# Adding a window mask to attention scores: VectorE add in place of a TensorE product, and an earlier copy of the queries

## The chip, the core and the metric

The kernel runs on one core of a Trainium2 chip. A core has TensorE (PE, with its weight loads PEld), VectorE (DVE), ScalarE (ACT) and GpSimd (POOL), and SyncE (SP), which issues most DMAs. The metric is the device time of one execution in microseconds.

## The reference, cut to what matters

A block of a vision-language model: four residual layers over x of 16 tiles of 128 x 1024. The change touches the third layer, a windowed cross-attention with 8 heads of 16 channels. Each position attends to the 16 keys around it.

```python
q = _pointwise(Wq, bq, x)            # 128 channels x 1024 positions
k = _pointwise(Wk, bk, cond)         # padded by 8 and 7 positions, as v is
k_win = k[:, :, idx].reshape(B, H, hd, T, W)      # idx: 16 positions around each t
dots = jnp.einsum('bhdt,bhdtw->bhtw', qh, k_win) * scale
attn = jax.nn.softmax(dots, axis=-1)
out = jnp.einsum('bhtw,bhdtw->bhdt', attn, v_win)
```

## The kernel before, in words

The kernel has two halves. The first holds the layers one to three: a channel cross-attention (stage a, with the layer norm a), a quantised gated FFN (stages b and d), and the windowed attention (stages d, c and e). The second half, an FFN with experts, starts when the first has ended; the change doesn't touch it.

The first half is a software pipeline. `steps` runs 20 steps (16 tiles plus a lag of 4). In step i five tiles are in work: a = i, b = i - 1, d = i - 2, c = i - 3, e = i - 4, each at another stage. From i = 4 to i = 15 all five are there. Every step has eight slots s = 0 to 7, and each engine runs its own hand-written list of work by slot, with semaphores between the engines. Each engine works in order.

The windowed attention of tile c has 8 blocks of 128 positions. For a block TensorE (`scores`, L787) multiplies four groups of 32 queries with the 47 keys that their windows span, for all 8 heads at once: 8 x 47 = 376 columns, in float32. The keys lie in `kz`, one copy per head with the other heads' channels set to zero; GpSimd makes it (`masks`, L412), 16 products a tile. Of the 47 columns only 16 belong to a query's window. The others get -1e30 from `band` (bf16, 128 x 376): L797 opens the bank with a product of the identity and `band`, and L801 adds the scores to it. There are two banks, `sbank[:, j % 2]`.

VectorE then takes the maximum of each head (L672, into `top`), subtracts it (L682, into `shifted`, by a view of `top` broadcast over the columns), ScalarE takes the exponential (L547, `probs`), VectorE transposes in 32 x 32 pieces (L699, `probsT`), and TensorE multiplies with the values (L945, `pvbank`, here called the pv group) from `vbd`, a rearranged copy of the values `vt` that eight SP DMAs fetch for each pair of blocks. VectorE divides by the sum (L665, L675, `pvn`) and transposes (L690, `oc`).

The slots are shifted against each other: in slot s TensorE does the scores of block s + 1 (blocks 0 and 1 in slot 0) and the pv group of block s - 2, VectorE the maximum and the subtract of block s, the normalisation (L665, L675, L690) of block s - 3 and the transpose L699 of block s - 1, ScalarE the exponential of block s. A negative block is one of the tile before.

Other work of a step that the prediction names, by slot:

- GpSimd, in order: xs of tile b (L427 twice, `xsg` and `xsu`, after the normalisation of b), mean of a, x2 (L432, waits for `y_read`), masks 0 to 2 of the first half of the keys, the query weights (L378 waits for `var_c`, then L381), masks 3 to 7, moments of a (L404 to L410), prod (L450), masks 0 to 3 of the second half, inter (L460), xsi (L463), mean of b (L385), two masks, moments of b (L389 to L395), two masks.
- VectorE: maxima of xsi, of xsg and of xsu (L705, L715 in slots 0, 1 and 2), x3o (L746, slot 3), the dequantised y (L750, slot 4, signals `y_read`), the statistics of c (L647 to L653, slot 5), x1 (L757), gact and uact (L760, L764, slot 6), silu (L769, slot 7).
- ScalarE in slot 7: the exponential of block 7, the copy of the values (L610), the sum of b (L508), the query bias and the query copy `qsb` (L623, L628), the square of b (L513), the normalisation of a (L498). The normalisation of b (L519) opens the next step.
- TensorE in slot 7: the query projection from `wqs` and x2 (needs x1 of tile a), half of the values' projection, a pv group. In slot 0: the padding product (L817, L818, waits for the values' copy), then `scores(0)`, which waits for the query copy. The projection of the keys (slot 4) waits for x3o, the context product of tile a (slot 5) for `y_read`.

Of the kernel before, what the change touches and what calls it, by code (L numbers as in the profile page):

```python
# [76 lines left out]
def flamingo(nc, x, ctx_in, ctxT_in, g_xattn, g_ffn, gate_t, s_gate, up_t, s_up, down_t, s_down, inv_gate, inv_up,  # L77
# [12 lines left out]
    with ExitStack() as outer:  # L90
# [25 lines left out]
        with ExitStack() as ctx:  # L116
# [133 lines left out]
            def psum(name, shape, dt=F32):  # L250
# [39 lines left out]
                gu_read tanh_done xsi_scale xsi_rounded qi_ready qiT_done qiT_copied y_done x2_ready  # L290
                wqs_ready qbias_ready q_done q_copied k_done k_copied kz0_ready kz1_ready v_done vt_ready vbd0_in vbd1_in s_done
                shifted_ready probs_ready probsT_ready pv_done pv_read oc_ready o_done x3_ready x3_stored
# [186 lines left out]
            def _(act):  # L479
# [42 lines left out]
                def step(i, p, turn):  # L522
# [7 lines left out]
                    for s in range(NB):  # L530
# [70 lines left out]
                        if E and s == 5:  # L601
                            act.wait_ge(S["x3_ready"], e + 1)
                            act.dma_start(x3_dram[e], x3o[:]).then_inc(S["x3_stored"], 16)
                        if DD and s in (6, 7):
                            n = s - 6
                            act.wait_ge(S["v_done"], 3 * d + n + 1)
                            if C:
                                for q in range(2):
                                    act.wait_ge(S[f"vbd{q}_in"], 128 * (2 * c + 1 + n))
                            act.activation(vt[:, 4 * n:4 * n + 4, :, 0:HD],  # L610
                                           vbank.rearrange("p (j h d) -> p j h d", j=4, d=HD), ACT.Copy) \
                                .then_inc(S["vt_ready"], 1)
# [4 lines left out]
                        if A and s == 7:  # L617
                            sum_b(a, p)
                        if DD and s == 7:
                            act.wait_ge(S["q_done"], d + 1)  # L620
                            if positive(d):
                                act.wait_ge(S["q_copied"], d)
                            act.activation(qbias, sbank[:, 0, QC:QC + 1], ACT.Identity, bias=bqc[:],  # L623
                                           scale=-HD ** -0.5).then_inc(S["qbias_ready"], 1)
                            act.wait_ge(S["qbias_ready"], d + 1)
                            if C:
                                act.wait_ge(S["s_done"], (c + 1) * NB)
                            act.activation(qsb[:], big1[:], ACT.Identity, bias=qbias, scale=HD ** -0.5) \  # L628
                                .then_inc(S["q_copied"], 1)
                        if A and s == 7:  # L630
                            square_b(a, p)
                        if s == 7 and live(a + 1, T):
                            normalise_a(a + 1, 1 - p)

# [3 lines left out]
            def _(dve):  # L638
                oa, ob, od, oc_ = (Order(S[f"order_{g}"]) for g in "abdc")
                om = [Order(S[f"order_m{g}"]) for g in "abc"]  # L640
# [14 lines left out]
                def step(i, p, turn):  # L655
                    (a, b, d, c, e), (A, B, DD, C, E) = tiles_of(i)
                    for order, t in ((oa, a), (ob, b), (od, d), (oc_, c)):
                        order.tile(t)
                    for s in range(NB):
# [7 lines left out]
                        if C:  # L667
# [3 lines left out]
                            sj = sbank[:, s % 2, 0:HEADS * SPAN].rearrange("p (h w) -> p h w", h=HEADS)  # L671
                            dve.tensor_reduce(top[s % 2][:], sj, AX.X, ALU.max).then_inc(oc_.sem, oc_.up())  # L672
                        if normal:
# [4 lines left out]
                        if C:  # L678
                            dve.wait_ge(oc_.sem, oc_.count())
                            if positive(n - 1):  # L680
                                dve.wait_ge(S["probs_ready"], n - 1)
                            dve.tensor_tensor(shifted[s % 2][:], sj,  # L682
                                              top[s % 2][:].unsqueeze(2).broadcast_to([P, HEADS, SPAN]), ALU.subtract) \
                                .then_inc(S["shifted_ready"], 1)
# [90 lines left out]
            def _(pe):  # L775
# [11 lines left out]
                def scores(j, c):  # L787
# [7 lines left out]
                    if positive(n - 1):  # L795
                        pe.wait_ge(S["shifted_ready"], n - 1)
                    pe.matmul(sbank[:, j % 2, 0:HEADS * SPAN], identb[:], band[:].rearrange("p h w -> p (h w)"),  # L797
                              start=True, stop=False, skip_group_check=True)
                    for u in range(4):
                        t0 = P * j + SUB * u  # L800
                        ins = pe.matmul(sbank[SUB * u:SUB * u + SUB, j % 2, 0:HEADS * SPAN], qsb[:, t0:t0 + SUB],  # L801
                                        kz[:, :, t0:t0 + SPAN], start=False, stop=True, skip_group_check=True)
                    ins.then_inc(S["s_done"], 1)

                def step(i, p, turn):
# [4 lines left out]
                    for s in range(NB):  # L810
# [98 lines left out]
                        if DD and s == 7:  # L909
                            pe.wait_ge(S["wqs_ready"], d + 1)  # L910
                            if C:
                                pe.wait_ge(S["shifted_ready"], c * NB + NB - 1)
                            pe.matmul(sbank[:, 0, QC:QC + 1], wqs[:], sc[:, 12:13], start=True, stop=True)
# [560 lines left out]
```

## Time and profile before

| | |
|---|---|
| median of 3 runs | 1636.63 us (1635.73 to 1642.53) |
| the profiled execution | 1640.27 us |
| its span, first to last instruction | 1638.2 us |
| mean granted TensorE clock | 0.948 of full |
| PE busy, share of the span | 1472.4 us, 90% |
| DVE | 726.6 us, 44% |
| ACT | 584.9 us, 36% |
| POOL | 471.7 us, 29% |

The shares are means over both halves. The first half ends near 720 us. Matmuls are pipelined and their ends are modelled, so a busy TensorE isn't one at its peak. A clock of 1.00 stands for 2.4 GHz, 0.50 for 1.2 GHz.

### The profile page before, as it was taken

How to read it: one execution, taken by the hardware profiler on the slowest of the kernel's cores; microseconds unless marked ns; L12 is line 12 of the kernel's file. 1: busy time of each engine (PE TensorE's matmuls, PEld its weight loads, DVE VectorE, ACT ScalarE, POOL GpSimd, SP SyncE). 2: the span in 40 equal slices, each digit the busy share in tenths (PEclk: the TensorE clock that was granted, in tenths of full speed). 3: DMA queues.
4: the chain of work that ended last, by engine and by line, in shares of the span. 5: the costliest groups of instructions: out<-in, count | busy, mean ns of one | idle time of the engine just before them, and what ended most of it. 6: DMA issues, size and time to landing. Idle time of an engine off the chain costs nothing.

```text
span 1638.2 us, 33086 instructions
## 1 busy us (share of the span) xinstructions
PE 1472.4 (90%) x13380; PEld 923.2 (56%) x13490; DVE 726.6 (44%) x1590; ACT 584.9 (36%) x863; POOL 471.7 (29%) x619
## 2 busy tenths in 40 slices
PE   6578998999999897837999999999999999999995
PEld 3344455445555443315667676666676666666762
DVE  1236777777777776555443131131231311312202
ACT  1466666666666664222541211212112121021110
POOL 1157665556667664301210000000000000000100
PEclk9679999999999999867999999999999999999997
DMA  9323333333333222144641002011010020110101
GB/s 356 116 77 93 93 96 97 97 106 100 108 100 120 81 57 59 48 144 143 205 155 53 27 0 77 0 38 38 0 64 13 6 71 0 38 38 0 52 1 39
DMA packets 94845, 123.11 MB, mean 75 GB/s; under 512 B 13328, under 2 KB 71696, under 8 KB 94736
## 3 DMA queue, kind: packets, MB, share of 16 engines
q1 hardware_dynamic: 86672, 99.76, 19.5%
q10 hardware_dynamic: 8064, 21.85, 3.5%
q8 instruction: 75, 1.23, 0.3%
q14 instruction: 34, 0.28, 0.1%
HBM read 84.86 MB, written 18.87 MB: 63 GB/s over the span
## 4 chain that ended last, share of the span: by engine, by line
PE 46%; DMA 3%; DVE 3%; ACT 2%; issue 1%; POOL 0%; POOLq 0%; DVEq 0%; SPq 0%; ACTq 0%
PE ub L1389 23%; PE yb L1406 21%; PE xbank L1349 1%; DMA x_tiles<-in_up_w 1%; DMA inv_up_or_beta<-in_up_w 1%; PE lb L1369 1%; DVE down_lo L1232 1%; DMA inv_gate_or_gamma<-in_up_w 1%; DVE xT L1225 0%; ACT hT L1168 0%; DVE st L1193 0%; DVE hT L1265 0%; ACT hf L1164 0%; ACT rl L1160 0%; DMA inv_up_or_beta<-in_ln_beta 0%
## 5 line engine op out<-in xcount | busy, mean ns | idle before, releaser
L1265 DVE TENSOR_TENSOR hT<-hf,hT 128x512 bf16<-128x512 f32 x80 | 59.7, 747 | 538.7 <-ACT hT L1168 538.7
L1389 PE MATMUL ub<-xT,up_hi 128*128 128x256 bf16 x2048 | 254.9, 273 | 0.0
L1406 PE MATMUL yb<-down_hi,hT 128*128 128x512 bf16 x961 | 242.0, 379 | 3.3
L1389 PEld LDWEIGHTS ub<-xT,up_hi 128*128 128x128 bf16 x2048 | 200.4, 98 | 36.8
L1160 ACT ACTIVATE rl<-ub 128x512 f32<-128x512 f32 x64 | 38.1, 595 | 450.3 <-PE ub L1389 450.3
L414 POOL TENSOR_SCALAR kz<-kp,headmask 128x528 f32<-128x528 f32 (+1 forms) x256 | 180.9, 725 | 0.2 <-POOL kz L414 0.2
L1406 PEld LDWEIGHTS yb<-down_hi,hT 128*128 128x128 bf16 x1024 | 99.0, 98 | 103.7
L1389 PE MATMUL ub<-xT,up_lo 128*128 128x256 bf16 x1024 | 132.7, 273 | 0.0
L1406 PE MATMUL yb<-down_lo,hT 128*128 128x512 bf16 x512 | 131.4, 379 | 0.0
L945 PE MATMUL pvbank<-vbd,probsT 128*32 128x68 f32 x4096 | 98.5, 236 | 31.3 <-DMA vbd<-vt 15.7
L801 PE MATMUL sbank<-kz,qsb 128*32 128x376 f32 x1024 | 119.9, 543 | 0.0
L945 PEld LDWEIGHTS pvbank<-vbd,probsT 128*32 128x32 f32 x4096 | 78.3, 114 | 67.8 <-issue 49.8
L1168 ACT ACTIVATE hT<-hf 128x512 bf16<-128x512 f32 x80 | 50.3, 629 | 165.6 <-DVE hf L1257 163.1
L1389 PEld LDWEIGHTS ub<-xT,up_lo 128*128 128x128 bf16 x1024 | 100.2, 98 | 11.6
L1100 POOL TENSOR_TENSOR st<-st,neg_half 128x1 f32<-128x1 f32 x16 | 8.8, 547 | 314.2 <-DVE st L1198 314.2
L547 ACT ACTIVATE probs<-shifted 128x376 f32<-128x376 f32 x128 | 65.5, 512 | 92.7 <-DVE shifted L682 92.7
L1096 POOL TENSOR_TENSOR st<-st,neg_half 128x1 f32<-128x1 f32 x16 | 9.7, 605 | 287.3 <-DVE st L1198 287.3
L672 DVE TENSOR_REDUCE top<-sbank 128x8 f32<-128x376 f32 x128 | 64.6, 504 | 51.8 <-PE sbank L801 51.8
L699 DVE STREAM_TRANSPOSE probsT<-probs 128x512 f32<-128x512 f32 x128 | 85.7, 670 | 2.4 <-ACT probs L547 2.4
L1406 PEld LDWEIGHTS yb<-down_lo,hT 128*128 128x128 bf16 x512 | 50.1, 98 | 60.4
L1106 POOL TENSOR_TENSOR x_tiles<-x_tiles,inv_up_or_beta 128x1024 f32<-128x1024 f32 x16 | 37.5, 2346 | 151.3 <-DMA x_tiles<-x_scratch 134.2
L682 DVE TENSOR_TENSOR shifted<-sbank,top 128x376 f32<-128x376 f32 x128 | 69.1, 540 | 0.1
(209 smaller groups left out, 2318.5 us busy)
## 6 DMA issues: line engine op xcount, KB each, us to landing
vbd<-vt SPq DMA_DIRECT2D x512, 34.0 KB, 1.9
x_tiles<-x_scratch SPq DMA_DIRECT2D x32, 512.0 KB, 3.4
x_tiles<-in_x SPq DMA_DIRECT2D x16, 512.0 KB, 3.9
ctxa<-in_ctx SPq DMA_DIRECT2D x16, 512.0 KB, 5.1
ctxT<-in_ctxT SPq DMA_DIRECT2D x16, 512.0 KB, 4.3
ctxc<-in_ctx SPq DMA_DIRECT2D x16, 512.0 KB, 3.5
x_scratch<-x3o ACTq DMA_DIRECT2D x16, 512.0 KB, 3.0
out<-x_tiles ACTq DMA_DIRECT2D x16, 512.0 KB, 2.7
```

What stands on the lines that cost most here:

```text
L414: pool.tensor_scalar(kz[:, h, lo:hi], kp[:, lo:hi], headmask[:, h:h + 1], 1.0, ALU.mult, ALU.mult) \
L547: act.activation(probs[s % 2][:, :, 0:SPAN], shifted[s % 2][:], ACT.Exp) \
L672: dve.tensor_reduce(top[s % 2][:], sj, AX.X, ALU.max).then_inc(oc_.sem, oc_.up())
L682: dve.tensor_tensor(shifted[s % 2][:], sj, top[s % 2][:].unsqueeze(2).broadcast_to([P, HEADS, SPAN]), ALU.subtract) \
L699: dve.transpose(probsT[q][:].rearrange("p h k t -> p (h k t)"), probs[q][:].rearrange("p h w -> p (h w)")).then_inc(S["probsT_ready"], 1)
L801: ins = pe.matmul(sbank[SUB * u:SUB * u + SUB, j % 2, 0:HEADS * SPAN], qsb[:, t0:t0 + SUB], kz[:, :, t0:t0 + SPAN], start=False, stop=True ...
L945: ins = pe.matmul(pvbank[SUB * (h % 4):SUB * (h % 4) + SUB, o:o + 4 * (HD + 1)], probsT[q][:, h, k, :], vbd[j // 2 % 2][:, j % 2, k, :, h, :],
L1160: act.activation(rl[:], ub[:, s, :], ACT.Relu).then_inc(S["relu_done"], 1)
L1168: act.activation(hT[s][:, 0, :], hf[:], ACT.Copy).then_inc(S["hid_hi"], 1)
L1265: dve.tensor_tensor(hT[s][:, 1, :], hf[:], hT[s][:, 0, :], ALU.subtract).then_inc(S["hid_lo"], 1)
L1389: ins = pe.matmul(ub[:, c % 2, W2 * b:W2 * b + W2], w[wa][:, k, c0 + P * b:c0 + P * b + P], xT[xa][:, k, :], start=(q == 0 and k == 0), st ...
L1406: ins = pe.matmul(yb[:, j, HALF * h:HALF * h + HALF], hT[c % 2][:, xa, W2 * b + P * j:W2 * b + P * j + P], w[wa][:, k0 + b, HALF * h:HALF ...
```

## The change

The product with the identity goes. VectorE adds `band` while it moves the scores from PSUM to `shifted`; the maximum is then taken from `shifted`, and the subtract works on `shifted` in place. The two new semaphores are `banded` (after the add) and `top_ready` (after the maximum, in place of the counter `oc_`). TensorE waits for `banded` of the block two before, instead of `shifted_ready`. The wait for the exponential of two blocks before moves from the subtract to the add. On ScalarE the query bias and copy move ahead of the values' copy in slot 7, and the normalisation of a moves ahead of the square of b.

```diff
@@ ScalarE, step, slot 7 @@
+                        if DD and s == 7:
+                            act.wait_ge(S["q_done"], d + 1)
+                            if positive(d):
+                                act.wait_ge(S["q_copied"], d)
+                            act.activation(qbias, sbank[:, 0, QC:QC + 1], ACT.Identity, bias=bqc[:],
+                                           scale=-HD ** -0.5).then_inc(S["qbias_ready"], 1)
+                            act.wait_ge(S["qbias_ready"], d + 1)
+                            if C:
+                                act.wait_ge(S["s_done"], (c + 1) * NB)
+                            act.activation(qsb[:], big1[:], ACT.Identity, bias=qbias, scale=HD ** -0.5) \
+                                .then_inc(S["q_copied"], 1)
                         if DD and s in (6, 7):
                             n = s - 6
                             act.wait_ge(S["v_done"], 3 * d + n + 1)
...
                         if A and s == 7:
                             sum_b(a, p)
-                        if DD and s == 7:
...
+                        if s == 7 and live(a + 1, T):
+                            normalise_a(a + 1, 1 - p)
                         if A and s == 7:
                             square_b(a, p)
-                        if s == 7 and live(a + 1, T):
-                            normalise_a(a + 1, 1 - p)
@@ VectorE, step @@
                             dve.wait_ge(S["s_done"], n + 1)
                             sj = sbank[:, s % 2, 0:HEADS * SPAN].rearrange("p (h w) -> p h w", h=HEADS)
-                            dve.tensor_reduce(top[s % 2][:], sj, AX.X, ALU.max).then_inc(oc_.sem, oc_.up())
+
+                            if positive(n - 1):
+                                dve.wait_ge(S["probs_ready"], n - 1)
+                            dve.tensor_tensor(shifted[s % 2][:], sj, band[:], ALU.add).then_inc(S["banded"], 1)
+                            dve.wait_ge(S["banded"], n + 1)
+                            dve.tensor_reduce(top[s % 2][:], shifted[s % 2][:], AX.X, ALU.max).then_inc(S["top_ready"], 1)
...
                         if C:
-                            dve.wait_ge(oc_.sem, oc_.count())
-                            if positive(n - 1):
-                                dve.wait_ge(S["probs_ready"], n - 1)
-                            dve.tensor_tensor(shifted[s % 2][:], sj,
+                            dve.wait_ge(S["top_ready"], n + 1)
+                            dve.tensor_tensor(shifted[s % 2][:], shifted[s % 2][:],
                                               top[s % 2][:].unsqueeze(2).broadcast_to([P, HEADS, SPAN]), ALU.subtract) \
                                 .then_inc(S["shifted_ready"], 1)
@@ TensorE, scores @@
                     if positive(n - 1):
-                        pe.wait_ge(S["shifted_ready"], n - 1)
-                    pe.matmul(sbank[:, j % 2, 0:HEADS * SPAN], identb[:], band[:].rearrange("p h w -> p (h w)"),
-                              start=True, stop=False, skip_group_check=True)
+                        pe.wait_ge(S["banded"], n - 1)
                     for u in range(4):
                         t0 = P * j + SUB * u
                         ins = pe.matmul(sbank[SUB * u:SUB * u + SUB, j % 2, 0:HEADS * SPAN], qsb[:, t0:t0 + SUB],
-                                        kz[:, :, t0:t0 + SPAN], start=False, stop=True, skip_group_check=True)
+                                        kz[:, :, t0:t0 + SPAN], start=True, stop=True, skip_group_check=True)
@@ TensorE, step, slot 7 @@
                             if C:
-                                pe.wait_ge(S["shifted_ready"], c * NB + NB - 1)
+                                pe.wait_ge(S["banded"], c * NB + NB - 1)
```

## Rows read from the trace of the kernel before

**Rows 1.** Busy time by stretch: start and end, length, engines (count), granted clock, DMA, GB/s

```profile
300.00:400.00 100.00, 91.40 (x1190) 50.82 (x1192) 75.12 (x191) 64.48 (x100) 68.81 (x98) 0.97 0.34 104
...
426.00:429.50 3.50, 3.50 (x50) 1.47 (x49) 3.43 (x12) 3.16 (x5) 3.24 (x7) 0.55 0.03 8
```

**Rows 2.** Waits from 127 to 680 us: total us, times, longest

```profile
PE sbank L797 <- ACT qsb L628: 23.6, 15, 1.7
```

**Rows 3.** Timeline of ScalarE: start, us, engine, line; the query copy of steps 3 and 16

```profile
161.32 1.11 ACT L628 ACTIVATE qsb<-big,small_a 128x1024 f32<-128x1024 f32 x1
...
643.72 1.11 ACT L628 ACTIVATE qsb<-big,small_a 128x1024 f32<-128x1024 f32 x1
```

**Rows 4.** Timeline of VectorE and GpSimd, one step; in brackets the idle time before

```profile
406.28 1.24 DVE L750 SCALAR_TENSOR_TENSOR x<-big,small_b,wsd 128x1024 f32<-128x1024 f32 x1
...
410.32 1.25 DVE L647 BATCH_NORM_STATS2 stats_c<-x 128x6 f32<-128x512 f32 x2
411.91 0.16 DVE L653 TENSOR_SCALAR stats_c<-stats_c 128x1 f32<-128x1 f32 x1
...
407.60 2.36 POOL L432 TENSOR_TENSOR x<-x 128x1024 f32<-128x1024 f32 x1 [0.92 <-DVE x L750]
...
412.15 0.55 POOL L378 TENSOR_TENSOR stats_c<-stats_c,neg_half 128x1 f32<-128x1 f32 x1
...
428.55 2.15 POOL L427 TENSOR_TENSOR xsg<-xb,inv_gate_or_gamma 128x1024 f32<-128x1024 bf16 x1
...
430.74 1.22 DVE L715 TENSOR_REDUCE small_b<-xsg 128x1 f32<-128x1024 f32 x1
...
435.62 0.19 DVE L665 RECIPROCAL rden<-pvbank 128x8 f32<-128x8 f32 x1
438.49 1.28 DVE L746 SCALAR_TENSOR_TENSOR x3o<-big,boc,x 128x1024 f32<-128x1024 f32 x1 [0.38 <-PE big L783]
440.91 0.21 DVE L665 RECIPROCAL rden<-pvbank 128x8 f32<-128x8 f32 x1 [1.13 <-PE pvbank L945]
442.92 1.24 DVE L750 SCALAR_TENSOR_TENSOR x<-big,small_b,wsd 128x1024 f32<-128x1024 f32 x1
```

**Rows 5.** Timeline of one block's slot on TensorE and VectorE

```profile
431.51 0.33 PE L797 MATMUL sbank<-band,identb 128*128 128x376 bf16 x1
...
431.77 0.84 PE L801 MATMUL sbank<-kz,qsb 128*32 128x376 f32 x8
...
431.98 0.50 DVE L672 TENSOR_REDUCE top<-sbank 128x8 f32<-128x376 f32 x1
...
432.60 0.54 DVE L682 TENSOR_TENSOR shifted<-sbank,top 128x376 f32<-128x376 f32 x1
433.05 0.30 DVE L690 STREAM_TRANSPOSE oc<-pvn 128x128 f32<-128x128 f32 x1
```

**Rows 6.** Timeline of ScalarE at the end of a step

```profile
421.70 0.60 ACT L610 ACTIVATE vt<-tbank 128x512 f32<-128x512 f32 x1 [1.16 <-PE tbank L931]
...
423.52 1.11 ACT L628 ACTIVATE qsb<-big,small_a 128x1024 f32<-128x1024 f32 x1
```

**Rows 7.** Groups of VectorE by shape: count, busy us, mean ns, idle before

```profile
L705 DVE TENSOR_REDUCE small_b<-gact 128x1 f32<-128x512 f32 x16 | 10.4, 649 | 3.5 <-POOL gact L463 3.5
```

**Rows 8.** Timeline in the second half; by line, shortest/median/longest ns

```profile
760.29 2.12 POOL L1113 TENSOR_TENSOR up_lo<-inv_up_or_beta,up_hi 128x1024 bf16<-128x1024 f32 x1 [25.62 <-ACT up_hi L1145]
760.77 2.20 DVE L1265 TENSOR_TENSOR hT<-hf,hT 128x512 bf16<-128x512 f32 x1 [2.42 <-ACT hT L1168]
...
L1265 DVE TENSOR_TENSOR hT<-hf,hT x80: 691/692/2207, 760.8 to 1609.7; 128x512 bf16<-128x512 f32 x80
...
L769 DVE SCALAR_TENSOR_TENSOR sig<-sig,uact x16: 654/921/1099, 92.0 to 642.0; 128x512 f32<-128x512 f32 x16
...
L414 POOL TENSOR_SCALAR kz<-kp,headmask x256: 683/704/1198, 113.8 to 679.7; 128x528 f32<-128x528 f32 x64, 128x512 f32<-128x512 f32 x64
...
L682 DVE TENSOR_TENSOR shifted<-sbank,top x128: 531/540/550, 125.8 to 706.6; 128x376 f32<-128x376 f32 x128
```

More of the change, by code:

```diff
@@ L290, in flamingo @@
                 gu_read tanh_done xsi_scale xsi_rounded qi_ready qiT_done qiT_copied y_done x2_ready
-                wqs_ready qbias_ready q_done q_copied k_done k_copied kz0_ready kz1_ready v_done vt_ready vbd0_in vbd1_in s_done
+                wqs_ready qbias_ready q_done q_copied k_done k_copied kz0_ready kz1_ready v_done vt_ready vbd0_in vbd1_in s_done banded top_ready
                 shifted_ready probs_ready probsT_ready pv_done pv_read oc_ready o_done x3_ready x3_stored
@@ L618, in step @@
                             sum_b(a, p)
-                        if DD and s == 7:
[L620 to L629, printed above, removed]
+                        if s == 7 and live(a + 1, T):
+                            normalise_a(a + 1, 1 - p)
                         if A and s == 7:
                             square_b(a, p)
-                        if s == 7 and live(a + 1, T):
-                            normalise_a(a + 1, 1 - p)
                 steps(T, LAG, step)
@@ L638, in _ @@
             def _(dve):
-                oa, ob, od, oc_ = (Order(S[f"order_{g}"]) for g in "abdc")
+                oa, ob, od = (Order(S[f"order_{g}"]) for g in "abd")
                 om = [Order(S[f"order_m{g}"]) for g in "abc"]
@@ L656, in step @@
                     (a, b, d, c, e), (A, B, DD, C, E) = tiles_of(i)
-                    for order, t in ((oa, a), (ob, b), (od, d), (oc_, c)):
+                    for order, t in ((oa, a), (ob, b), (od, d)):
                         order.tile(t)
```

## The prediction

> **What bounds the kernel now.** I read three views in this order. First the busy time by stretch: between 300 and 400 us TensorE is shown 91% busy, VectorE 75%, GpSimd 69% [rows 1], so TensorE looks like the limit, with the others not far off. Matmul ends are modelled, so that alone decides nothing. Second, the waits: TensorE's one long wait that recurs in every step is the first band product of a tile, which waits 1.71 us for the copy of the queries, 23.6 us in all [rows 2]. Third, the timeline of one step (one turn of the loop over i), followed as a ring, since what matters is which engine returns late to the same point.
>
> The starts of the query copy give the period: from 161.32 to 643.72 us there are 13 steps [rows 3], 482.4 us or 37.11 us each. I take the step from 406 to 444 us as the model; it lasts 442.92 - 406.28 = 36.64 us.
>
> The ring goes through two engines [rows 4]. VectorE ends L750 (y_read) at 406.28 + 1.24 = 407.52. GpSimd then works almost without a break: x2, eight key masks with the query weights between them, the moments of a, prod, eight more masks, inter, xsi, the moments of b, and xsg, which ends at 428.55 + 2.15 = 430.70. That is 23.18 us after y_read, and from 407.60 on GpSimd has no idle time of note. VectorE stands waiting for it: L715 starts at 430.74. From there VectorE needs 4.88 us to the reciprocal of block slot 3 (435.62), about 2.87 us to L746 (of which 0.38 us is a wait for TensorE), 1.28 us for L746, a wait of 1.13 us for TensorE, 2.01 us from 440.91 to L750, and 1.24 us for L750. Without the two waits this ring is 36.64 - 0.38 - 1.13 = 35.13 us. So TensorE sets the step today, but the GpSimd and VectorE ring lies only 1.5 us behind it, and 2.0 us behind the mean. A change that takes from TensorE and adds to VectorE must be summed on that second ring.
>
> **What is removed.** In each of 8 blocks the band product goes. Its start lies 0.26 us before the first score matmul (431.51 and 431.77) [rows 5]; the 0.33 us of its own overlap the next. That is 8 x 0.26 = 2.1 us of TensorE a step.
>
> **What moves.** ScalarE copies the values at 421.70, then sums b, and only then copies the queries at 423.52 [rows 6]. With the queries first, the copy needs only q_done and, in queue order, the exponential of block 7. In this step it could start some 1.7 us earlier, and the values' copy behind it 0.45 us later, which TensorE waits for before its padding product. The net is 1.71 - 0.45 = 1.3 us a step at best. Queued behind the query copy are the values' copy and the sum of b (some 0.6 us later); the tanh stays ahead. GpSimd asks for that sum only after xsi, so its delay is hidden; were that cover gone, it would cost those 0.6 us. The last square of b now comes after the normalisation of a and starts when its mean is there, about 0.2 us earlier than now. No DMA is issued by a moved step; SP and GpSimd queues keep their order. TensorE alone would so win 3.3 us a step.
>
> **What is added.** Per block VectorE gets one add over 128x376, reading PSUM and one SBUF tensor (band). Nearest row: the present subtract, same form, 0.54 us. It has a wait on its own end before the maximum, so nothing overlaps: 0.54 + 0.03 (an estimate: L715 starts 0.04 us after xsg, its releaser) = 0.57 us from start to start. The maximum now reads SBUF. From SBUF 512 elements take 649 ns [rows 7]; and 1024 take 1.22 us [rows 4], 1.1 ns an element; so 376 take 0.50 us, as from PSUM now [rows 5], and I take no gain. The subtract now has two SBUF inputs. The row for that is L1265, 512 elements in 0.69 us when undisturbed [rows 8], so 0.55 us for 376: +0.01. Sum: 0.58 us a block. Bounds: 0.45 us, if the add overlapped like the subtract today (432.60 to 433.05 [rows 5]), and 0.70 us, were the later operations slower by 0.06 us each. I take 0.58, as each piece has a near row. The Trainium skill ("VectorE: DVE Perf Modes", The TRN2 errata) gives VectorE a fixed cost of 58 cycles from SBUF and 120 from PSUM. By it maximum and subtract would each be 0.065 us cheaper and the time about 5 us lower; the rows here don't bear it out for the maximum.
>
> The waits on TensorE become looser: the bank is free after the add, not after the subtract. But the add and maximum stand ahead of pvn (L675), which TensorE's next pv group waits for, so that comes 0.58 us later in each slot.
>
> **The hidden price: the second SBUF input.** In the trace an instruction of VectorE with two SBUF inputs and one of GpSimd that reads SBUF exclude each other. GpSimd's L1113 runs from 760.29 to 762.41; VectorE's L1265 starts at 760.77 and takes 2.20 us instead of 0.69, so it ends 0.56 us after GpSimd's [rows 8]. The other way round, L769 (two SBUF inputs) takes 0.92 us in the median against 0.65 at least, and a mask up to 1.20 us against 0.68 [rows 8]. The subtract is free of this now, because one input is PSUM: its 128 times lie between 0.531 and 0.550 us, beside GpSimd or not [rows 8]. After the change it is not. The Trainium skill ("SBUF — State Buffer", Who interferes with whom) says that a VectorE instruction with two SBUF inputs and a GpSimd instruction reading SBUF hold a shared port for their whole length; by that rule the change loses, and the trace agrees, with 2.20 us for 0.69.
>
> Its price, with y_read as zero. Slot 5: VectorE is late now, so it begins at once, and its subtract comes at 0.11 (reciprocal) + 0.57 (add) + 0.62 (now from maximum to subtract, 431.98 to 432.60) = 1.3 us, while x2 (L432) holds until 2.44. The subtract ends near 2.86. The statistics follow at 3.6 and end at 5.35 (1.75 us, 410.32 to 412.07 now); GpSimd's L378 starts at 5.43, now at 412.15 - 407.52 = 4.63: +0.8 us [rows 4]. In slots 6, 7 and 1 the subtract meets masks or prod. VectorE waits some 0.3 us each, which is hidden before the wait for xsg; GpSimd loses the reading time of a 376 element operation, at most 376 x 1.1 ns = 0.41 us, and I take 0.3, since its own start-up overlaps: +0.9. In slots 2 to 4 GpSimd is idle. Less 0.2 for the earlier square of b, xsg ends at 23.18 + 0.8 + 0.9 - 0.2 = 24.7 us. Then VectorE: 35.13 - 23.18 = 11.95, plus 3 slots x 0.58 = 1.74. Ring: 24.7 + 11.95 + 1.74 = 38.4 us. TensorE's work between L746 and the context product about fits beside VectorE's there, as now, so TensorE idles over 3 us a step elsewhere, the query copy waits for a late exponential of block 7, and the 3.3 us gained are lost as idle time.
>
> **Sum.** 38.4 - 37.1 = 1.3 us x 13 steps = 17 us. The step before them is built alike, and I put it at +0.5. For the last two steps and the drain of the pipeline I have no rows of their own and bound them: -1.5 (twice a part of the query copy's gain) to +5 (8 slots x 0.58, if all wait for pvn); I take +1. Everything after the first half is untouched and follows it, so all of it shows. In all +18.5 us. The profiled execution took 1640.27 us (span 1638.2, 2.1 around it) and would take 1659; it lies 3.6 above the median of the three runs, 1636.63, so the forecast is 1636.6 + 18.5 = 1655 us.
>
> **Rivals.**
> (1) No exclusion: the subtract with a [128, 8] broadcast as second input may not collide as L1265 does. Then ring = 23.18 - 0.3 + 11.95 + 1.74 = 36.6 us, 13 x -0.5 = -7, +1.7 elsewhere: 1631 us. Against it: L1265 [rows 8]. For it: no row has a broadcast second input in SBUF.
> (2) TensorE stays the bound and the ring finds room, as it would if the long GpSimd run were not in the way: -3.3 x 13 = -43, 1593 us, clearly faster. It decides if L715 for xsg doesn't wait for GpSimd. Against it: L715 starts 0.04 us after xsg ends.
> (3) The clock: after the 1.71 us wait TensorE's granted clock was 0.55 (1.2 and 2.4 GHz mixed) from 426 to 429.5 us [rows 1]. If the new idle time puts such a stretch between L746 and the context product, its 3 us of work there (an estimate from the 4.4 us between the end of L746, 439.77, and that of L750, 444.16 [rows 4]) grow by 1.5 us inside the ring: 39.9 x 13, +36 in all, 1673 us.
> (4) The exclusion is there but mostly beside waits, ring 37.2: 1640 us.
>
> **How the numbers follow.** Forecast 0.50; rival 1 0.20 (two thirds of it within 0.5%, one third below); rival 2 0.07; rival 3 0.13; rival 4 0.10. About 0.5% (8 us) is what a measurement can tell from no change. Slower: 0.50 + 0.13 = 0.63. Same: 0.13 + 0.10 = 0.23. Faster: 0.07 + 0.07 = 0.14. The range runs from rival 1 to rival 3 with its bound of 0.70 us a block: 1629 to 1676. The forecast's own range is 1645 to 1668.
>
> **What would show it.** Right: steps of 38 to 39 us between query copies; subtracts up to 1.6 us long where L432 runs, and masks of 1 us; L378 waiting for VectorE; xsg ending 24 to 25 us after y_read; TensorE at 85% busy, with waits for pvn and q. Wrong: all subtracts at 0.55 us (rival 1), a period near 34 us (rival 2), a clock under 1 between L746 and the context product (rival 3). An add that takes clearly more or less than 0.54 us would move the sum by 5 us for each 0.13.

## The result and the profile after

The changed kernel takes 1659.32 us in the median of four runs (1656.61 to 1660.72), the kernel before on the same chip 1637.5: a ratio of 1.013, with an interval of 1.010 to 1.015. The profiled execution took 1660.72 us, its span is 1658.6. The forecast was 1655 us, 18.5 above the kernel before; measured are 21.8.

The page of the changed kernel: busy time and share of each engine, and two of its costliest groups.

```profile
span 1658.6 us, 32958 instructions
...
PE 1426.5 (86%) x13252; PEld 918.0 (55%) x13362; DVE 828.8 (50%) x1718; ACT 581.9 (35%) x863; POOL 491.8 (30%) x619
...
L414 POOL TENSOR_SCALAR kz<-kp,headmask 128x528 f32<-128x528 f32 (+1 forms) x256 | 198.3, 790 | 0.2 <-POOL kz L414 0.2
L685 DVE TENSOR_TENSOR shifted<-shifted,top 128x376 f32<-128x376 f32 x128 | 107.4, 839 | 0.1
```

VectorE is busy 102 us more than before (828.8 and 726.6). The 128 adds are 64 of them (128 x 0.503). Some 38 have no instruction of their own: the subtract, 0.540 us each before [rows 8], now takes 0.839 in the mean. The maximum adds 5 us, and all other lines together are 6 us less. GpSimd does the same work and is busy 20 us longer, TensorE 46 us less. The clock is as before, 0.946.

By line, shortest, median and longest (ns), in the changed kernel:

```profile
L675 DVE TENSOR_TENSOR shifted<-sbank,band x128: 483/498/550, 124.8 to 727.0; 128x376 f32<-128x376 f32 x128
...
L677 DVE TENSOR_REDUCE top<-shifted x128: 545/545/547, 125.4 to 727.5; 128x8 f32<-128x376 f32 x128
...
L685 DVE TENSOR_TENSOR shifted<-shifted,top x128: 537/544/2152, 126.0 to 728.2; 128x376 f32<-128x376 f32 x128
```

The median of the subtract hasn't moved; its longest went from 550 to 2152 ns. Here is why, in one step of the changed kernel (VectorE and GpSimd; compare [rows 4]):

```profile
379.08 1.24 DVE L753 SCALAR_TENSOR_TENSOR x<-big,small_b,wsd 128x1024 f32<-128x1024 f32 x1
...
380.58 2.36 POOL L432 TENSOR_TENSOR x<-x 128x1024 f32<-128x1024 f32 x1
...
381.55 1.80 DVE L685 TENSOR_TENSOR shifted<-shifted,top 128x376 f32<-128x376 f32 x1
...
385.90 0.55 POOL L378 TENSOR_TENSOR stats_c<-stats_c,neg_half 128x1 f32<-128x1 f32 x1 [0.63 <-DVE stats_c L653]
...
393.12 3.42 POOL L414 TENSOR_SCALAR kz<-kp,headmask 128x512 f32<-128x512 f32 x4
...
402.72 0.62 DVE L685 TENSOR_TENSOR shifted<-shifted,top 128x376 f32<-128x376 f32 x1
...
402.97 2.39 POOL L427 TENSOR_TENSOR xsg<-xb,inv_gate_or_gamma 128x1024 f32<-128x1024 bf16 x1
...
405.39 1.22 DVE L718 TENSOR_REDUCE small_b<-xsg 128x1 f32<-128x1024 f32 x1 [1.24 <-POOL xsg L427]
```

The subtract of slot 5 starts at 381.55, while GpSimd's x2 runs until 380.58 + 2.36 = 382.94, and ends 0.41 us after it, at 383.35. That makes the statistics late, and GpSimd waits 0.63 us for them. Four masks of 0.70 us take 3.42 us, for 3.13 before. y_read is at 380.32, xsg ends at 405.36: the GpSimd run is 25.04 us, 23.18 before. One part of that isn't the port: x2 starts 0.26 us after y_read, not 0.08, because the mean of a stands ahead of it in GpSimd's list and waits for a sum that ScalarE ends at 380.42.

Between query copies there are now 504.48 / 13 = 38.81 us, against 37.11 [rows 3]. The two copies of the changed kernel, from ScalarE's timeline:

```profile
161.11 1.11 ACT L613 ACTIVATE qsb<-big,small_a 128x1024 f32<-128x1024 f32 x1
...
665.59 1.11 ACT L613 ACTIVATE qsb<-big,small_a 128x1024 f32<-128x1024 f32 x1
```

The steps come in two lengths. Seven of the 13 between the starts of L753 from 146.43 to 651.86 us last 38.4 to 38.6 us, six 39.2 to 39.4. Four of the six long ones (from 301, 417, 495 and 574 us on) have what this stretch shows, and no short one has it:

```profile
441.50 2.15 POOL L427 TENSOR_TENSOR xsg<-xb,inv_gate_or_gamma 128x1024 f32<-128x1024 bf16 x1
...
441.91 2.14 DVE L685 TENSOR_TENSOR shifted<-shifted,top 128x376 f32<-128x376 f32 x1
443.98 0.30 DVE L693 STREAM_TRANSPOSE oc<-pvn 128x128 f32<-128x128 f32 x1
444.21 0.66 DVE L702 STREAM_TRANSPOSE probsT<-probs 128x512 f32<-128x512 f32 x1
444.80 1.17 DVE L718 TENSOR_REDUCE small_b<-xsg 128x1 f32<-128x1024 f32 x1
```

At 402.72 the subtract of slot 1 was 0.25 us ahead of xsg, and cost it 0.25 us. At 441.91 it comes 0.41 us behind, is held until xsg ends at 443.65, and the maximum of xsg starts 1.15 us after its input is there instead of 0.03. Whoever starts first decides over 0.8 us of the ring. Of the other two long steps one, from 146 us, is the first of the 13, and its x2 starts 1.76 us after y_read; the other, from 535 us, has TensorE's clock at 0.50 from 561 to 565 us, by the same stretch view as [rows 1], and VectorE waits 0.75 us for TensorE behind it:

```profile
561.00:565.00 4.00, 3.98 (x20) 3.87 (x20) 3.73 (x9) 1.46 (x3) 2.31 (x2) 0.50 0.21 52
```

TensorE's longest waits, and ScalarE's, from 127 to 700 us (total, times, longest):

```profile
ACT probs L547 <- DVE shifted L685: 153.6, 81, 4.4
...
PE pvbank L946 <- DVE pvn L680: 43.8, 41, 2.7
...
PE tbank L818 <- ACT vt L621: 32.7, 14, 2.5
```

Before, TensorE waited 23.6 us for the queries [rows 2]. It now waits 32.7 us for the values' copy, which stands behind the query copy, which stands behind the exponential of a late subtract; and 43.8 us for pvn. I read both as following the ring; one run below tests it for pvn.

The account: the 13 steps +22.1 us; the first query copy comes 1.7 us earlier and the step to the second is 1.5 us longer; the stretch from the query copy of step 16 to the end of the last x3o is 0.9 us shorter (79.4 for 80.3). Together +21.0 us; the spans differ by 20.4.

### The profile page after: what moved, and what is told of

It reads as the page before. It is cut to its first block, busy times and chain, and to the rows that moved or that the text cites. A ratio compares the mean times of both kernels' runs of the same rounds, so it can differ in the third digit from the quotient of the medians.

```text
span 1658.6 us, 32958 instructions
## 1 busy us (share of the span) xinstructions
PE 1426.5 (86%) x13252; PEld 918.0 (55%) x13362; DVE 828.8 (50%) x1718; ACT 581.9 (35%) x863; POOL 491.8 (30%) x619
## 4 chain that ended last, share of the span: by engine, by line
PE 46%; DMA 3%; DVE 3%; ACT 2%; issue 1%; POOL 1%; POOLq 0%; DVEq 0%; SPq 0%; ACTq 0%
PE ub L1390 23%; PE yb L1407 21%; DMA inv_up_or_beta<-in_up_w 1%; PE xbank L1350 1%; DVE down_lo L1233 1%; PE lb L1370 1%; DVE xT L1226 0%; DVE st L1194 0%; ACT hT L1169 0%; DMA x_tiles<-in_up_w 0%; DMA inv_up_or_beta<-in_down_w 0%; POOL up_lo L1114 0%; ACT hf L1165 0%; ACT rl L1161 0%; DMA inv_up_or_beta<-in_ln_beta 0%
## 5 line engine op out<-in xcount | busy, mean ns | idle before, releaser
L1390 PEld LDWEIGHTS ub<-xT,up_hi 128*128 128x128 bf16 x2048 | 200.4, 98 | 36.8
L414 POOL TENSOR_SCALAR kz<-kp,headmask 128x528 f32<-128x528 f32 (+1 forms) x256 | 198.3, 790 | 0.2 <-POOL kz L414 0.2
L1161 ACT ACTIVATE rl<-ub 128x512 f32<-128x512 f32 x64 | 38.1, 595 | 450.4 <-PE ub L1390 450.4
L685 DVE TENSOR_TENSOR shifted<-shifted,top 128x376 f32<-128x376 f32 x128 | 107.4, 839 | 0.1
L1107 POOL TENSOR_TENSOR x_tiles<-x_tiles,inv_up_or_beta 128x1024 f32<-128x1024 f32 x16 | 37.5, 2345 | 150.1 <-DMA x_tiles<-x_scratch 133.1
L675 DVE TENSOR_TENSOR shifted<-sbank,band 128x376 f32<-128x376 f32 x128 | 64.4, 503 | 33.4 <-PE sbank L802 33.4
```

The source lines that it names most:

```text
L414: pool.tensor_scalar(kz[:, h, lo:hi], kp[:, lo:hi], headmask[:, h:h + 1], 1.0, ALU.mult, ALU.mult) \
L675: dve.tensor_tensor(shifted[s % 2][:], sj, band[:], ALU.add).then_inc(S["banded"], 1)
L685: dve.tensor_tensor(shifted[s % 2][:], shifted[s % 2][:], top[s % 2][:].unsqueeze(2).broadcast_to([P, HEADS, SPAN]), ALU.subtract) \
L1161: act.activation(rl[:], ub[:, s, :], ACT.Relu).then_inc(S["relu_done"], 1)
L1390: ins = pe.matmul(ub[:, c % 2, W2 * b:W2 * b + W2], w[wa][:, k, c0 + P * b:c0 + P * b + P], xT[xa][:, k, :], start=(q == 0 and k == 0), st ...
```

## The experiments

Each ratio is against the kernel before, run on the same chip beside it (medians of 1637.5 to 1639.4 us). "Step" is the time between query copies. The runs were made on several chips, so the difference to the kernel before beside a run is the safer one where a few microseconds matter.

**The exclusion taken away.** The sum stays in PSUM, so no VectorE instruction of the block has two SBUF inputs.

```diff
-  dve.tensor_tensor(shifted[s % 2][:], sj, band[:], ALU.add)
+  dve.tensor_tensor(sj, sj, band[:], ALU.add)
   # maximum and subtract read sj; TensorE waits for shifted_ready, not banded
```

> The changed kernel, but the add writes its sum back into the PSUM bank, and the maximum and the subtract read it there, so that the subtract has one SBUF input only; TensorE waits for the subtract before it reuses the bank. Same number of VectorE operations. Theory (exclusion of GpSimd by the second SBUF input is what makes it slower than before): all subtracts near 0.54 us, masks near 0.69, a step of 36.6 us, 1630 to 1637 us. Rival (the add alone makes it slower): subtracts short, but a step of 38.5 us or more and 1655 to 1662 us.

1633.33 us, ratio 0.998 (0.996 to 1.000): 26 us below the changed kernel. Steps of 36.58 us until 272 us, then 37.5. The subtract by line:

```profile
L685 DVE TENSOR_TENSOR shifted<-sbank,top x128: 537/539/550, 126.7 to 706.8; 128x376 f32<-128x376 f32 x128
```

No subtract is held any more, and the ring without the exclusion has the length that rival 1 gave it (36.6 us). The later steps are longer for another reason, which two rows of TensorE show, the product sim x context (L841) in a short and in a long step:

```profile
208.91 2.02 PE L841 MATMUL big<-ctxT,xnT 128*128 128x128 f32 x16 [1.65 <-issue]
...
432.07 3.75 PE L841 MATMUL big<-ctxT,xnT 128*128 128x128 f32 x16 [1.50 <-issue]
```

The same 16 matmuls take 1.7 us longer after nearly the same wait. The stretches say at which clock (the third column from the end), first 200 to 240, then 400 to 440 us:

```profile
200.00:240.00 40.00, 33.14 (x486) 18.99 (x477) 34.81 (x85) 26.45 (x41) 27.44 (x40) 1.00 0.35 109
400.00:440.00 40.00, 35.70 (x440) 20.76 (x433) 34.67 (x87) 25.41 (x41) 24.27 (x34) 0.91 0.33 100
```

**The query copy alone**, in the kernel before: ScalarE's order of the change, with the product by the identity kept.

```diff
@@ the kernel before, ScalarE, slot 7 @@
+  query bias, query copy               # ahead of the values' copy
   values' copy; tanh; sum of b
-  query bias, query copy
-  square of b; normalisation of a + 1
+  normalisation of a + 1; square of b
```

> The kernel before with nothing but the new order on ScalarE (queries first, normalisation of a ahead of the square of b). Theory (TensorE sets the step of the kernel before): TensorE's wait for the query copy goes from 1.7 to near 0, its wait for the values' copy grows by 0.45, net 1.3 us x 14 steps = 18 us: 1619 us. Rival (another ring takes over at once, or the wait only moves): 1632 to 1638 us.

1613.44 us, ratio 0.986 (0.983 to 0.989), steps of 35.3 us. More than expected: 1.8 us a step. VectorE now waits for xsg, and the stretch 300 to 400 us shows TensorE fuller and at full clock, where [rows 1] had 91.40 us and 0.97:

```profile
300.00:400.00 100.00, 94.80 (x1249) 51.56 (x1249) 79.78 (x203) 70.71 (x108) 66.85 (x92) 1.00 0.36 108
```

From its timeline:

```profile
418.24 1.22 DVE L715 TENSOR_REDUCE small_b<-xsg 128x1 f32<-128x1024 f32 x1 [1.11 <-POOL xsg L427]
```

The wait for the queries had cost twice: its own 1.71 us, and a stretch at 0.55 of the clock behind it [rows 1]. I had priced the first alone. The second can be read in the kernel before by itself: in nine of the 13 steps the clock in the 3.5 us behind that wait is 0.52 to 0.66, and they last 37.4 us in the mean; in the other four it is 1.00, and they last 36.1 to 36.8 us.

What sets the step of 35.3 us is the ring, but with a branch that the prediction left out. VectorE doesn't wait for TensorE between the maximum of xsg and y_read. GpSimd, though, starts x2 0.85 us after y_read (428.73 + 1.24 = 429.97), where [rows 4] has 0.08:

```profile
428.73 1.24 DVE L750 SCALAR_TENSOR_TENSOR x<-big,small_b,wsd 128x1024 f32<-128x1024 f32 x1
...
429.47 1.04 ACT L487 ACTIVATE xn<-x_tiles 128x1024 f32<-128x1024 f32 x1
...
430.68 0.19 POOL L400 TENSOR_TENSOR stats_a<-stats_a,neg_inv 128x1 f32<-128x1 f32 x1 [10.37 <-ACT xn L487]
...
430.82 2.36 POOL L432 TENSOR_TENSOR x<-x 128x1024 f32<-128x1024 f32 x1
```

The mean of a (L400) stands ahead of x2 in GpSimd's list and waits for ScalarE's sum of a (L487). ScalarE has worked without a gap since 424.41, where it had waited for a subtract of VectorE. xsg then ends 23.58 us after y_read instead of 23.18, and 11.77 us from there to the next y_read make up the whole 35.35. So here the ring runs through three engines, and the 35.13 us of the prediction isn't its length.

**The band alone**: the changed kernel with ScalarE's old order.

```diff
@@ the changed kernel, ScalarE, slot 7 @@
-  query bias, query copy; values' copy; tanh; sum of b; normalisation of a + 1; square of b
+  values' copy; tanh; sum of b; query bias, query copy; square of b; normalisation of a + 1
```

> The changed kernel with the old order on ScalarE. Theory (in the changed kernel the step is set by the GpSimd and VectorE ring, and TensorE idles, so the query copy's place is hidden): 1656 to 1664 us, as the changed kernel. Rival (the early query copy gives its 18 us there as well): about 1677 us.

1660.72 us, ratio 1.015 (1.012 to 1.017), most steps 38.5 or 39.3 us. The same as the changed kernel within 1.4 us: what is worth 24 us in the kernel before is worth nothing behind the longer ring.

**The second SBUF input alone**, in the kernel before. The subtract reads `probs` in SBUF for the scores and becomes a comparison of the same form, so the scores reach the result through the maximum alone.

```diff
-  dve.tensor_tensor(shifted[s % 2][:], sj, top..., ALU.subtract)
+  dve.tensor_tensor(shifted[s % 2][:], probs[s % 2][:, :, 0:SPAN], top..., ALU.is_ge)
```

> The kernel before, in which the subtract takes its first input from SBUF (the old exponentials of the same buffer) in place of PSUM, with a comparison in place of the difference so that all stays finite; the scores are so left out of the result and only the maximum reads them. No operation is added or taken. Theory (two SBUF inputs exclude GpSimd): median near 0.55 us but up to 2.1 us beside x2, GpSimd's run from y_read to the end of xsg grows from 23.2 by 1.5 us, the ring reaches 36.8 us, just under the present step of 37.1, so 1637 to 1644 us. Rival (no exclusion for this form): 0.55 us throughout, 1637 us.

1640.67 us, ratio 1.001 (1.000 to 1.003), steps of 37.2 us in the mean, 37.3 in the later ones. By line:

```profile
L682 DVE TENSOR_TENSOR shifted<-probs,top x128: 523/540/2409, 126.6 to 704.2; 128x376 f32<-128x376 f32 x128
```

The holding is there in full (2409 ns at the longest), and nearly free. In the steps from 370 us on xsg ends 25.5 us after y_read (23.18 before), and the ring is the whole step of 37.3 us. It has grown by 2.2 us, more than the 1.7 expected, and TensorE's chain at 37.1 us had covered all but 0.2 of that. What the holding costs depends on what else binds.

**The same, with the query copy first**, so that nothing covers it:

> The kernel before with the queries first, and with the subtract's first input from SBUF (old exponentials, a comparison for the difference; the scores are left out of the result but for the maximum). No operation is added. TensorE's cover is thin here. Theory (the exclusion lengthens the ring by 1.5 to 1.7 us a step): 36.8 to 37.0 us a step, 1632 to 1638 us against 1613.4 for the queries first alone. Rival (it costs no more than the 2 to 3 us that it cost in the kernel before): 1616 us.

1649.73 us, ratio 1.008 (1.005 to 1.010). One input moved from PSUM to SBUF costs 36 us here, against 3 us above. I had expected some 21. The GpSimd run grew to 24.9 us, 1.7 more than in [rows 4]. The two steps in which the product sim x context takes 2.02 us last 36.8 us, as the ring had it. Most others last 38.1, and there the rest came from TensorE: its product waits 2.15 us, then runs in a stretch at 0.54 of the clock (timeline, then stretch), and VectorE waits 1.13 us for TensorE behind it.

```profile
402.68 3.62 PE L840 MATMUL big<-ctxT,xnT 128*128 128x128 f32 x16 [2.15 <-issue]
```

```profile
402.70:406.30 3.60, 3.60 (x19) 3.59 (x20) 3.60 (x8) 1.41 (x3) 2.02 (x1) 0.54 0.23 55
```

**Neither product nor add**: the changed kernel with the mask left out altogether, and the subtract reading PSUM. It prices the add, and what TensorE wins without its product.

```diff
-  dve.tensor_tensor(shifted[s % 2][:], sj, band[:], ALU.add)
-  dve.tensor_reduce(top[s % 2][:], shifted[s % 2][:], AX.X, ALU.max)
+  dve.tensor_reduce(top[s % 2][:], sj, AX.X, ALU.max)
   # the subtract reads sj; TensorE waits for shifted_ready
```

> The changed kernel without the add, and so without the band altogether: neither TensorE nor VectorE masks the scores (the mask is left out of the result); the maximum and the subtract read PSUM as in the kernel before, and the queries are copied first. It is the kernel with only the queries first (1613.4 us, 35.3 us a step) less 8 band products a step on TensorE. Theory (the GpSimd and VectorE ring of 35.1 us sets the step once the query copy is early, so the band product costs nothing): 1608 to 1613 us. Rival (TensorE is still the bound and the band product is worth its 2.1 us a step): about 1584 us.

1616.34 us, ratio 0.988 (0.983 to 0.992): no faster than the query copy alone with all its products. Steps are 34.4 us at best, but most are 35.5 to 36.8, and in those TensorE's clock falls (in four of them x2 also starts 0.85 us after y_read, as above). A stretch of a long step, and one of a step of 34.4:

```profile
316.00:320.00 4.00, 4.00 (x57) 3.03 (x56) 3.93 (x14) 1.57 (x4) 0.42 (x1) 0.81 0.20 48
341.00:352.00 11.00, 7.65 (x128) 5.35 (x128) 7.05 (x19) 7.86 (x13) 10.55 (x14) 1.00 0.28 81
```

So 2.1 us a step taken from TensorE bought at most 0.9, and that was given back in the other steps. Rival 2 had no case: even with nothing put on VectorE, the time is 1616, not 1593.

**pvn first.** TensorE waits 43.8 us for pvn in the changed kernel. Is this a cause, or the ring seen from TensorE? Here pvn goes ahead of the add.

```diff
+  dve.tensor_tensor(pvn[:]..., pv..., rden..., ALU.mult)
   dve.wait_ge(S["s_done"], n + 1)
   dve.tensor_tensor(shifted[s % 2][:], sj, band[:], ALU.add)
   ...
-  dve.tensor_tensor(pvn[:]..., pv..., rden..., ALU.mult)
```

> The changed kernel with the normalisation L680 (pvn) ahead of the add on VectorE, so that TensorE's pv groups no longer wait behind the add and the maximum. Same operations. Theory (TensorE's waits for pvn, 44 us in all, are idle time of an engine that is off the ring, so taking them away gives nothing): 1655 to 1661 us. Rival (those waits are where the change loses): 1625 to 1640 us.

1672.72 us, ratio 1.021 (1.017 to 1.026), steps of 39.7 us in the mean. A miss: 13 us slower than the changed kernel (11.5 by the differences to the kernel before), where I expected about its time. The wait for pvn fell to 18.9 us while the time rose. And in 11 of the 13 steps of the changed kernel VectorE waits for no other engine between the maximum of xsg and y_read, so TensorE's wait for pvn can't have made them longer. What the new order cost, in VectorE and GpSimd's timeline:

```profile
412.34 2.15 POOL L427 TENSOR_TENSOR xsg<-xb,inv_gate_or_gamma 128x1024 f32<-128x1024 bf16 x1
...
411.68 0.29 DVE L669 TENSOR_TENSOR pvn<-pvbank,rden 128x128 f32<-128x128 f32 x1
411.89 0.54 DVE L680 TENSOR_TENSOR shifted<-sbank,band 128x376 f32<-128x376 f32 x1
412.46 0.55 DVE L682 TENSOR_REDUCE top<-shifted 128x8 f32<-128x376 f32 x1
413.04 1.85 DVE L685 TENSOR_TENSOR shifted<-shifted,top 128x376 f32<-128x376 f32 x1
414.82 0.30 DVE L693 STREAM_TRANSPOSE oc<-pvn 128x128 f32<-128x128 f32 x1
415.05 0.66 DVE L702 STREAM_TRANSPOSE probsT<-probs 128x512 f32<-128x512 f32 x1
415.64 1.17 DVE L718 TENSOR_REDUCE small_b<-xsg 128x1 f32<-128x1024 f32 x1
```

From the reciprocal (411.46) to the subtract (413.04) there are 1.58 us; in the changed kernel 1.29 (440.62 to 441.91). There pvn stands between the maximum and the subtract that needs it, and the reciprocal is followed by an add that doesn't need it; here both pairs wait for their partner's end. The block is longer by 0.29 us, and its subtract in slot 1 comes after xsg has begun in eight of the twelve steps from 172 to 612 us, so that the maximum of xsg starts 1.15 us late, as in the long steps above. Those eight last 40.1 us, the first of them 41.1; the four others 39.2 to 39.7, for 38.5 in the changed kernel. From the maximum of xsg to y_read there are 14.33 us, for 13.43: three blocks of 0.29 us.

**One mask moved** in the changed kernel, from ahead of xsg to behind xsu, where GpSimd idles: 0.68 us less on the ring [rows 8].

```diff
-  masks(KH, UP, "kz1_ready", range(0, 4)) ... range(4, 6)) ... range(6, HEADS))
+  masks(KH, UP, "kz1_ready", range(0, 3)) ... range(3, 5)) ... range(5, HEADS - 1))
   ... xsg, xsu
+  masks(KH, UP, "kz1_ready", range(HEADS - 1, HEADS))
```

> The changed kernel with one key mask of GpSimd's 16 (0.69 us) moved from before xsg to after xsu, where GpSimd is idle. Nothing is added or taken. Theory (the step of the changed kernel is the ring through GpSimd's run up to xsg): the step gets shorter by 0.6 to 0.7 us, 1649 to 1652 us. Rival (VectorE's busy time, 35.9 of 40 us, sets the step by itself): 1658 to 1660 us.

1654.95 us, ratio 1.010 (1.006 to 1.015). That is 4.4 us less than the changed kernel, or 6.3 by the differences to the kernel before beside each; 7 to 10 were expected. The ring does set the step: xsg ends 24.37 us after y_read, 0.67 earlier. But the moved mask now meets the subtract of slot 2 (0.69 us for 0.54), so that the short steps are 0.5 us shorter and not 0.67. Six of the 13 are about 38.04 us, most others 38.7 to 38.9. The second kind is again the late subtract: in the step from 339.77 us xsg ends at 365.28, and its maximum starts at 366.43, 1.15 us later.

**The query copy first and one mask moved**, from the kernel before:

> The kernel before with the queries first and one key mask of GpSimd moved from before xsg to after xsu; the band stays a product on TensorE. All of the reference is computed. Theory (with the queries first the step is the GpSimd and VectorE ring; VectorE waits 1.1 us for xsg, and TensorE has 1.85 us of waits a step in hand): the step goes from 35.3 to 34.7 us, 1603 to 1608 us. Rival (TensorE or its clock takes over at once): 1611 to 1615 us, as the queries first alone.

1611.93 us, ratio 0.983 (0.979 to 0.986): the same as the query copy alone, where the ring theory wanted 5 to 10 us less. VectorE waits for both chains in a step:

```profile
406.01 0.21 DVE L667 RECIPROCAL rden<-pvbank 128x8 f32<-128x8 f32 x1 [1.05 <-PE pvbank L947]
...
418.27 1.22 DVE L717 TENSOR_REDUCE small_b<-xsg 128x1 f32<-128x1024 f32 x1 [1.11 <-POOL xsg L427]
...
431.01 0.21 DVE L667 RECIPROCAL rden<-pvbank 128x8 f32<-128x8 f32 x1 [0.79 <-PE pvbank L947]
```

Neither wait for TensorE is what kept the mask's 0.68 us: the one stands ahead of the wait for xsg, the other ahead of statistics for which GpSimd doesn't wait here. A row of GpSimd shows where they went:

```profile
413.37 0.19 POOL L389 TENSOR_TENSOR stats_b<-stats_b,pos_inv 128x1 f32<-128x1 f32 x1 [0.43 <-ACT xb L515]
```

GpSimd waits for ScalarE's square of b, 0.3 to 0.7 us in each of the twelve steps from 145 us on, and still starts x2 0.5 to 0.9 us late for the mean of a. ScalarE has had no gap since its query bias at 408.10, which had waited 0.27 us for TensorE's query projection. xsg ends 23.3 to 23.5 us after y_read, for 23.58 without the move. So ScalarE's queue, fed by VectorE and TensorE, takes the place of the mask. No run shortens it, so what it would be worth stays open.

Put together, in single steps from one kernel to the next: before 1637.5; queries first, 1613.4 (-24); without the band product, and so without a mask, 1616.3 (+3, within the spread of the runs); with the add in PSUM, 1633.3 (+17); with the sum in SBUF, 1659.3 (+26).

## Why the prediction came out as it did

- **The ring of GpSimd and VectorE becomes the bound: right.** Moving one mask off it gave time back, while the query copy's place made no difference. What my ring lacked is the branch through ScalarE to the mean of a: 0.18 us a step in the changed kernel, 0.8 us in the kernel with the queries first.
- **The exclusion: right, and with a broadcast second input too.** The Trainium skill ("SBUF — State Buffer", SBUF: two separate sides) says that whoever of the two starts first gets the shared ports for its whole instruction, and the other blocks. The traces agree to the end of the instruction: held subtracts end 0.41 us after x2, and xsg is longer by 0.24 us when the subtract is ahead. It costs 26 us of the changed kernel's time, more than the whole net loss of 21.8.
- **Slot 5: right.** L378 starts at 385.90, 5.58 us after y_read (forecast 5.43), late by about what x2 is late. GpSimd's run ends at 25.04 us (24.7).
- **Slot 1: the step that failed in part.** I wrote that VectorE's wait there is "hidden before the wait for xsg". It is, while the subtract starts before xsg. In four of 13 steps it starts behind, and 0.8 us is added to each, some 3 of the 5 us by which the 13 steps exceed my 17. Short steps came as forecast (38.4; measured 38.5). The rest comes from that 0.1, the first of the 13 and the one at half the clock, less a shorter last one.
- **The add: sized right by two errors.** It takes 0.50 us, not 0.54, and stands 0.53 from the maximum. The maximum takes 0.545, not 0.50. The sum, 0.58 us a block, holds: from y_read to y_read, less the GpSimd run, there are 38.56 - 25.04 = 13.5 us, where 13.7 was forecast. The Trainium skill ("VectorE: DVE Perf Modes", The TRN2 errata) has less fixed time from SBUF than from PSUM; here the maximum takes 0.545 us from SBUF and 0.50 from PSUM, so the traces don't agree for the maximum.
- **The query copy: lost, as forecast, but undersized.** I took 1.3 us a step; by itself it gives 1.8, since with the wait the slow stretch behind it goes too. The ring ends the gain there, so TensorE's own share may be larger. That error had no weight in the forecast, as the gain doesn't survive the ring; in rival 2 it would have.
- **TensorE's gain from the band product: not shown.** I took 2.1 us a step from the starts in its queue. The kernel with neither product nor add is no faster, but there the ring (34.6 us from y_read to y_read in the short steps) and the clock stand in the way, so it tests the gain in the time and not the 2.1.
- **The ends: wrong, and in luck.** The first step cost 1.5 us (0.5 forecast), the drain -0.9 (+1 forecast), and the first copy's lead of 1.7 us was in no term. Together -1.1 where I had +1.5. That hides half of the 5.1 us by which the 13 steps were too cheap, so the total is nearer than its parts.
- **Rival 3: no, with a trace of it.** Where it wanted the clock to fall, from the end of L749 to y_read, it was 1.00 in all 13 steps. It fell ahead of L749: the product sim x context took 2.72, 3.35 and 3.75 us for 2.02 in three steps, and in the last of them (0.50, above) VectorE waited 0.75 us. In the kernels with the sum in PSUM, with neither product nor add, and with the queries first and two SBUF inputs, this product was slow in most steps; with only the queries first, in none.

## What to carry to other kernels

When two chains lie within a few per cent, price a change on the second one too, with everything that it makes wait there, and follow every wait of its engines: one list item ahead of x2 brought a third engine into this ring. On VectorE, beside a busy GpSimd on whose run the step depends, keep one input of each two-input instruction in PSUM: written back in place, this add takes 0.531 us instead of 0.498 in the median, and the whole kernel 26 us less. And try the parts of a change separately: here one of the two, a new order on ScalarE, is worth 24 us by itself (1613 us, faster than both kernels), and the other hides it.

## What the runs showed of the hardware beyond the forecast

- The port is decided by the order of start. The same pair, subtract and xsg, costs 0.25 us of GpSimd when the subtract starts 0.25 us ahead, and 1.5 us of VectorE when it starts 0.41 us behind (0.62 and 2.14 us). In the run with pvn first it starts 0.04 us behind (213.02 and 212.98) and is held for 2.51 us. So an edit elsewhere that shifts VectorE by a few tenths of a microsecond flips it.
- Here less work on TensorE wasn't less time: without the band product (2.1 us a step by its queue) the kernel took 1616 us, with it 1613. After a wait of 1.5 to 2.4 us the same product of 16 matmuls took 2.02 us in some steps and 3.3 to 3.8 in others, of one kernel and with the same wait. What the engine did before it in the two cases, I can't tell apart from these rows.
- The maximum over 376 elements takes 0.550 us from PSUM too, if it follows directly on the add whose result it reads (L677 with the sum in PSUM), and 0.50 in the kernel before. The 0.05 us may belong to the order rather than to the memory; no run separates the two.
